# Layer two of a graph attention network in groups of 64 tiles instead of 32

## What was changed

One constant, the number of tiles in a group of layer two, goes from 32 to 64. The two halves of the fetch buffer hold 64 tiles each; the loop of two groups covers all 128 tiles in one turn, and 26 groups are done where all granules are needed. The marks of segment starts and ends are laid out over 64 partitions instead of 32 and stored there by two DMAs instead of four. Registers are still loaded for 32 tiles at a time (`REG_BATCH`). Layer one is untouched.

```diff
 GRANULE = 4
-ROWS2 = 32
+ROWS2 = 64
 PER_TILE = P // GRANULE
 SHIFTS = PER_TILE + 2
 BATCHES2 = TILES // P
```

## The computation

```python
def gat_conv(x, src, dst, W, att_src, att_dst, bias, heads):
    h = (x @ W).reshape(N, heads, Fout)
    a_s = jnp.einsum('nhc,hc->nh', h, att_src)
    a_d = jnp.einsum('nhc,hc->nh', h, att_dst)
    e = jax.nn.leaky_relu(a_s[src] + a_d[dst], NEG_SLOPE)
    m = jax.lax.stop_gradient(jax.ops.segment_max(e, dst, num_segments=N))
    ex = jnp.exp(e - m[dst])
    denom = jax.ops.segment_sum(ex, dst, num_segments=N)
    alpha = ex / (denom[dst] + 1e-16)
    out = jax.ops.segment_sum(h[src] * alpha[:, :, None], dst, num_segments=N)
    return out.reshape(N, heads * Fout) + bias
...
g = jax.nn.elu(gat_conv(service_emb, src, dst, W1, att_src1, att_dst1, b1, heads=2))
g = gat_conv(g, src, dst, W2, att_src2, att_dst2, b2, heads=1)
ctx = g[context_idx].reshape(2048, -1)
return jnp.concatenate([user_emb[user_idx], ctx], axis=1) @ fc_w + fc_b
```

## Where the time went without the edit

| | |
|---|---|
| time, median of 3 runs (lowest to highest) | 3656.6 us (3656.3 to 3656.87) |
| the profiled execution: its time, its span | 3661.74 us, 3660.0 us |
| mean granted clock of TensorE | 0.751 |
| busy over the span: PE, DVE, ACT, POOL | 56%, 68%, 4%, 52% |
| 128 tiles of layer two, first fetch to first matmul of the division | 2872.87 to 3068.02 us |

### Profiler output for the unedited kernel

The page is one execution under the profiler, slowest core; times in us unless marked ns, Lnnn a source line. Parts: engine busy times, 40 slices in busy tenths (PEclk is TensorE's granted clock), DMA queues, the critical chain, the costliest instruction groups (busy, mean ns, idle before and its releaser), DMA issues. The chain is left out here.

```text
span 3660.0 us, 34401 instructions
## 1 busy us (share of the span) xinstructions
PE 2048.8 (56%) x7338; PEld 1081.5 (30%) x7339; DVE 2481.8 (68%) x5951; ACT 147.3 (4%) x392; POOL 1915.7 (52%) x2037
## 2 busy tenths in 40 slices
PE   1211112555555555555555566555469243999999
PEld 1211100212211112221111122221125122888887
DVE  9999966777776667777766677776663255555554
ACT  0000002000000000000000000000003000100000
POOL 0500027777777777777777777777741473400000
PEclk6555555788787777778877778777775566999999
DMA  2100011111111111111111111111112113955544
GB/s 89 39 0 0 0 37 36 29 29 28 28 28 29 28 28 29 28 28 29 28 28 28 28 29 28 29 28 29 28 29 74 28 27 93 210 236 230 233 187 192
DMA packets 105676, 216.60 MB, mean 59 GB/s; under 512 B 56763, under 2 KB 60155, under 8 KB 92952
## 3 DMA queue, kind: packets, MB, share of 16 engines
q0 software_dynamic: 64416, 72.05, 10.9%
q1 hardware_dynamic: 39265, 126.13, 9.0%
q10 hardware_dynamic: 1808, 16.64, 1.2%
HBM read 101.21 MB, written 113.27 MB: 59 GB/s over the span
## 5 line engine op out<-in xcount | busy, mean ns | idle before, releaser
L1079 POOL DMA_INDIRECT layer_fetched<-table,layer_rows_now x1792 | 1729.4, 965 | 561.1 <-issue 536.2
L1126 PE MATMUL layer_ps_sum<-layer_onehot,layer_fetched 128*65 128x256 f32 (+1 forms) x3584 | 1170.8, 426 | 264.2 <-DVE layer_onehot L1255 160.5
L1255 DVE SCALAR_TENSOR_TENSOR layer_onehot<-layer_ps_weights,layer_places_now,layer_weights_now 128x256 f32<-128x256 f32 (+1 forms) x1792 | 828.4, 465 | 47.1 <-issue 46.0
L1237 DVE TENSOR_TENSOR graph_acc<-graph_acc,layer_ps_sum 65x256 f32 (+1 forms) x1792 | 715.9, 399 | 32.3 <-PE layer_ps_sum L1126 14.8
L1126 PEld LDWEIGHTS layer_ps_sum<-layer_onehot,layer_fetched 128*65 128x65 f32 x3584 | 404.2, 148 | 1020.6 <-DVE layer_onehot L1255 983.0
L1644 DVE TENSOR_TENSOR dense_results<-dense_ps,dense_fc_b 128x500 f32<-128x500 f32 x400 | 271.3, 678 | 251.0 <-PE dense_ps L1699 251.0
L1105 PE MATMUL layer_ps_scores<-all_ident,layer_fetched 128*64 128x128 f32 (+1 forms) x112 | 29.5, 413 | 520.2 <-DMA layer_fetched<-table,layer_rows_now 520.2
L1699 PE MATMUL dense_ps<-dense_w_high,dense_x_low 128*128 128x500 f32 x800 | 312.1, 390 | 0.1
L1699 PE MATMUL dense_ps<-dense_w_low,dense_x_high 128*128 128x500 f32 x800 | 311.4, 389 | 0.0
L1699 PE MATMUL dense_ps<-dense_w_high,dense_x_high 128*128 128x500 f32 x800 | 311.2, 389 | 0.0
L1167 DVE TENSOR_TENSOR layer_own_loop<-layer_ps_scores,graph_marks 64x256 f32<-64x256 f32 (+1 forms) x30 | 11.9, 397 | 399.9 <-PE layer_ps_scores L1105 399.9
(11 more groups left out here) (292 smaller groups left out, 1686.5 us busy)
## 6 DMA issues: line engine op xcount, KB each, us to landing
out<-dense_results SPq DMA_DIRECT2D x80, 1250.0 KB, 4.4
layer_fetched<-table,layer_rows_now POOLq DMA_INDIRECT x1792, 2.4
dense_raw<-in_L_rec_fc_w ACTq DMA_DIRECT2D x4, 2500.0 KB, 12.5
update_inverse<-inverses POOLq DMA_DIRECT2D x50, 128.0 KB, 2.7
dense_fc_b<-in_L_rec_fc_b ACTq DMA_DIRECT2D x5, 1250.0 KB, 12.5
table<-sort_table SPq DMA_DIRECT2D x1, 3369.1 KB
table<-update_rows SPq DMA_DIRECT2D x25, 134.0 KB, 2.7
sort_nodes<-in_L_rec_service_emb SPq DMA_DIRECT2D x1, 3125.0 KB
```

The lines of the kernel that those rows point to most:

```text
L1079: nc.gpsimd.indirect_dma_start(fetched[:, r, :], None, table, bass.IndirectOffsetOnAxis(ap=rows_now[:, r:r + 1], axis=0)).then_inc(landed[ ...
L1126: nc.tensor.matmul(ps_sum[r % SLOTS][0:LOADS, 0:heads * P], fetched[:, half * rows + r, 0:LOADS], onehot[:, r % SLOTS].rearrange("p h c -> ...
L1237: v.tensor_tensor(to, to, ps_sum[q % SLOTS][0:LOADS, 0:heads * P].rearrange("p (h c) -> p h c", h=heads), ALU.add).then_inc(added, 1)
L1255: v.scalar_tensor_tensor(out=onehot[:, r % SLOTS, :, :], in0=lane_close.unsqueeze(1).to_broadcast([P, heads, P]), scalar=places_now[:, r:r ...
```

## Expected

The prediction took GpSimd's row gather, plus the work after the last landing, to bound layer two: 15.0 + 1.9 + 0.3 - 1.5 - 1.0 = +14.7 us on 3656.6 us, giving 3671 us, range 3666 to 3675 us.

## On the chip

Slower: a run takes 0.82% more time than it did.

With groups of 64 tiles the kernel takes 3687.11 us (median of 4 runs, 3684.95 to 3688.78) against 3656.73 us (4 runs): a ratio of 1.0082, with a 95% interval of 1.0065 to 1.0099. That is 30.4 us slower.

A forecast was written before the change was run, and what follows sets the result against it.

The forecast's parts named there:

- The fetches set the pace, and only what follows the last landing counts: Layer two: GpSimd's row gather, a fetch every 1.25 us, sets the pace; earlier groups' sums stay hidden behind it.
- 32 more tiles in the tail cost 15.0 us, and a stop for registers in the middle 1.9 us: Layer two's last group: sums of 64 tiles wait for all 128 to land, +15.0 us; mid-group register load, +1.9 us.
- Preparation grows by 0.3 us: Layer two, last group: small copies and scans over 64 tiles add an estimated 0.3 us.
- Two seams fewer give back 1.5 us: Layer two's gather: two of three seams between groups of fetches go, 0.73 us each, 1.5 us saved.
- Two fewer stores of the marks give back 1.0 us: Marks' stores: two of four perhaps go, 0.78 us of issue each; 1.0 us counted, as those left carry twice as much.
- The dense layer starts that much later and runs as before: Dense layer: starts 14.7 us later with its own time unchanged, so 3656.6 + 14.7 = 3671.3 us.
- The rival, a dense layer that gains from an earlier high clock: Dense layer: TensorE, busy 30 us beforehand, clocks up earlier, returning nearly all 14.7 us, 3657 us; within 0.2%: chance 0.04.

## Review

### Why the prediction was right for layer two and wrong for the whole

The kernel became 30.4 us slower (3687.11 us), where 14.7 us were forecast (3671 us). The loss has two halves. In the profiled executions 15.7 us lie in layer two and around it: the sums of the last group, which can't start before all fetches have landed, went from 15.0 to 32.1 us, and small terms give some of that back. The other 14.7 us are a slower dense layer (574.7 to 589.4 us): its gathers of the same bytes take 41% more time of the DMA engines. This second half is a side effect of building a different program, and it isn't a cost of taller groups: adding nothing but an unused 1 MB tensor in HBM to the changed kernel brought the dense layer back to 574.1 us and the total to 3674.03 us (one run), 16.8 us above the kernel before.

Point by point:

- **The fetches set the pace, and only what follows the last landing counts.** Right. TensorE waits 36.12 us for the last landing after the change, against 14.45 us before. With groups of 16 tiles the tail's sums fell to 7.8 us, and the stretch of layer two from 195.2 to 189.6 us.
- **32 more tiles in the tail cost 15.0 us, and a stop for registers in the middle 1.9 us.** Right: 32.13 us instead of 14.99 us, which is 17.1 us more, with a gap of 2.04 us in the middle.
- **Preparation grows by 0.3 us.** Mis-sized: it grew by 0.81 us. Most of that, 0.48 us, lies between the turning of the segment tails and the turning of what is carried across tiles (1.86 instead of 1.38 us).
- **Two seams fewer give back 1.5 us.** Right: from the first fetch to the last group's scores 1.69 us less.
- **Two fewer stores of the marks give back 1.0 us.** Wrong: the issue got shorter by 1.4 us (1.72 instead of 3.11 us), but the first fetch came only 0.13 us sooner. Before layer two starts, the marks must have landed, and a store of twice the size took 2.8 us to land instead of 2.2 us. The remaining 0.7 us are open.
- **Nothing was forecast for the jump past the unused loop and for the division.** From the last sum to the division it took 0.5 us more, in the division 0.9 us less. The latter is scatter of the one trace of the kernel before: with its unused loop written twice, that kernel took 16.44 us there, as the changed one does, and not 17.32 us.
- **"The dense layer starts that much later and runs as before."** This is the step that failed. Up to the dense layer the sum of 14.7 us held (15.7 us measured), with some luck: the missing gain at the marks and the scatter in the division, 0.9 us each, nearly cancel. The dense layer then added 14.7 us that the prediction did not have; that this equals the forecast sum is chance. With the kernel before delayed by 18.6 us ahead of the dense layer, that layer still took 574.0 us. With the changed kernel freed of a loop that is never entered, it took 575.0 us, although the longer tail was still there. So neither the later start nor the longer stretch before it is the cause. With the kernel before given that loop twice, it took 587.4 us (one run). The same instructions were executed in each pair, up to a branch.
- **The rival, a dense layer that gains from an earlier high clock.** It didn't come. TensorE's granted clock reached full speed no earlier: it was between its levels in the stretch from 22 to 24 us into the dense layer before (0.77) and from 24 to 26 us after (0.65). One later fall, behind a wait for gathered rows, cost about 1.5 us by estimate. The clock is not the cause of the loss: with gathers four tiles ahead it stayed at full speed from 30 us into the layer on, and the dense layer still took 588.5 us.

Why 41% more gather time becomes 14.7 us: the DMA engines are nearly full in the first 115 us of the dense layer. Before, their packets fill 87% to 99% of the time there, with loads of the weights, 1250 KB of stores for each tile, and the gathers. A dearer gather packet thus finds little slack. TensorE's matmuls wait 11.1 us more for gathered rows, and run 3.6 us longer in all. Letting the gathers run four tiles ahead instead of two left the time at 3687.84 us and only raised their time to landing from 9.9 to 23.5 us.

The stores land in 12.1 instead of 6.3 us, though their own packets cost no more (50.2 and 50.5 us of all engines). The Trainium skill says in "DMA: Bandwidth & Descriptors", section "Queues, rings and completion order", that a DMA engine takes turns between the queues that have work for it, one whole packet at a time. By that rule a slower packet of one queue also holds up the packets of the others, and the trace agrees: the stores land 5.8 us later though their own packets take only 0.3 us more in all. The Trainium skill gives in "HBM Reference", section "Latency", 0.2 us for an access to HBM on average and 2 us at high load; no run here shows the time of a single access.

What stays open: the trace has no addresses. That the unused tensor, and the code that is never executed, move the gathered tables, the output or the program against one another in HBM is an inference, not shown, from a change that adds no work and yet turns slow gathers into fast ones. Which of them must not meet which, and at what distance, was not tried. Both gathered tables are slow in the changed kernel (9.9 and 9.1 us to landing, against 6.7 and 6.2 us).

### What to carry to other kernels

Where a gather sets the pace and the work on its rows hides under the next gather, the size of a group is paid once, behind the last landing: shorter groups shorten that tail as long as their preparation stays hidden, and cost a seam each, and here more stores of the marks ahead (with groups of 16 they and what follows took 9.48 instead of 6.68 us). Before a difference is put down to a change, split it by stages: a loss in a stage that the change doesn't touch may come with the building of another program, and an unused tensor in HBM, or never executed code added to the kernel before, tells it from the change's own price. Here that stage is one whose DMA engines are nearly full. Letting its gathers run further ahead gave nothing back; taking bytes or gathers out of it was not tried.

### What the runs showed of the hardware

- The same gathers (2.10 MB in 2048 packets) beside the same stores took 47.5 to 49.3 us of all 16 DMA engines in five programs (their share of a stretch of 130 us was 36.5% to 37.9%), and 64.8 to 73.8 us in three others. The dense layer took 574.0 to 575.0 us with the first kind and 587.4 to 589.4 us with the second. No program lay between.
- Passing a loop that isn't entered can cost sequencer time on the path. In the kernel of groups of 64, from the last sum to the next matmul TensorE's sequencer took 4.76 us with the loop and 1.78 us without it. How much is no fixed price: the same code took 5.42 us with the unused tensor declared and 5.87 us with gathers four tiles ahead in the dense layer. With groups of 32 it took 4.27 us with one such loop and 4.57 us with two, and with groups of 16 it took 1.98 us. What sets it was not looked for.
